# Idle products of ones around the conditioner and between factor pieces, and the last store in two halves

## The chip, the cores and the metric

The kernel runs as one program on the 8 cores of one Trainium2 chip, each core with its own 16 of the 128 batch rows. The cores do not talk to each other. The time is device microseconds of the slowest core, so one unlucky core sets it. Cores 0 to 3 are one die, 4 to 7 the other.

## The reference, cut to what matters

Per core: `x` is 16 sequences of 64 tokens of 256 features, `cond` is 16 rows of 256.

```python
# layer 0: a conditioner makes four low-rank factors per sequence (rank 8)
h = gelu(layernorm(cond) @ W1 + b1)          # (16, 256)
w = h @ W2 + b2                              # W2 is 256 x 8192, 8.4 MB
a1, bb1, a2, bb2 = split(w, 4)               # each (16, 256, 8)
y = gelu((x @ a1) @ bb1^T)
x = (y @ a2) @ bb2^T + x
# layer 1: film(rmsnorm(x)), attention within a sequence, residual
#          film(rmsnorm(x)), MLP 256 -> 1024 -> 256 with gelu, residual
```

## The kernel before

All work is written out by hand per engine, in order, with semaphores. x is held transposed, in NCH = 4 chunks of C = 256 tokens.

**Loads.** SyncE issues all loads at the start, in this order: `cond`, the first piece of W2, `head` (W1, vectors), `b2`, the other pieces of W2 with x after the fourth, then the FiLM, query/key and value/projection weights, and, after the first factor is finished, the MLP weights. W2 comes as 16 pieces `w2c_in[m][k][odd]` of 512 KB, four for each factor m.

**TensorE, conditioner.** L826: two transposes of the normalised cond (they need `ident_made` and `cond_step`). L843: the hidden products, 8 instructions, which need `ln_done`; that in turn needs `head_in`. L836, `factor_open`: the bias of a factor. L1062: a constant from the query and key biases into `ps_q[0]`. ScalarE's gelu turns the hidden sums into `hid`, which every `factor` piece reads.

**TensorE, factors.** `factor(m, k, odd)` (L891) waits for its piece of W2 and issues 8 MATMUL instructions. Four pieces make a factor; ScalarE evacuates it. `a_transpose` (L904), `to_rank` (L917), `order_b` (L926) and `from_rank` (L934) apply the factors to x. `keep_busy(n)` (L1054) issues n products of the 128x128 tile `ones_f` with itself into `ps_q[0]`, which nothing reads; each is two MATMUL instructions in the trace. Before the change it stands at three places between the pieces of factor 3, and once before the MLP. The last piece, `factor(3, 1, 1)`, is followed by `keep_busy(2)`, `order_b(1)`, `film_products(0)` (L947), `from_rank(1)`, and then the attention and the MLP (L818 to L820).

**GpSimd** fills `ident`, `sel`, `chunk_order`, the epsilons, `hid` and last `ones_f` by memsets, and makes the identity and selection matrices by three selects. **VectorE** waits for all seven memsets (`memset_done` 7) before it uses `ones_f` for `qb_rep` and `bias_cols`.

**The end.** The output leaves in four stores of 256 KB, each as soon as VectorE has written it (L734, `out_done`):

```python
            for p in range(NP):
                for d in range(KT):
                    sp.wait_ge(out_done, KT * p + d + 1)
                    sp.dma_start(out_d[p, d], out_sb[p][d]).then_inc(out_stored, 16)
            sp.wait_ge(out_stored, 16 * NP * KT)
```

Of the kernel before, what the change touches and what calls it, by code (L numbers as in the profile page):

```python
# [27 lines left out]
P = 128  # L28
D = 256
KT = D // P  # L30
# [10 lines left out]
NP = 2  # L41
# [12 lines left out]
def build_program(nc):  # L54
    def dram(name, shape, kind="ExternalInput"):
        return nc.dram_tensor(name, shape, F32, kind=kind).ap()
# [12 lines left out]
    out_d = dram("out_t", [NP, KT, P, W], kind="ExternalOutput")  # L69

    ctx = ExitStack()
    with ctx:
        def sb(name, shape, dt=F32):
            return ctx.enter_context(nc.sbuf_tensor(name, shape, dt))

        def sem(name):
            return ctx.enter_context(nc.semaphore(name))
# [4 lines left out]
        def w2c_sb(m):  # L82
            return stream[:, m, :].rearrange("p (k o g d) -> p k o g d", k=KT, o=2, g=R // 2)
# [4 lines left out]
        def later(m, at, *shape):  # L88
# [38 lines left out]
        ones_f = sb("ones_f", [P, P])  # L127
# [22 lines left out]
        out_sb = [[gz_all[:, PC * p:PC * (p + 1)].rearrange("p c k n -> p (c k n)")[:, d * W:(d + 1) * W] for d in range(KT)]  # L150
                  for p in range(NP)]
# [40 lines left out]
        ps_q = [ctx.enter_context(nc.psum_tensor(f"ps_q{n}", [P, BANK], F32)) for n in range(UR)]  # L192
# [33 lines left out]
        out_stored = sem("out_stored")  # L226

        memset_done = sem("memset_done")
        ident_made = sem("ident_made")
        sel_made = sem("sel_made")  # L230
        order_made = sem("order_made")
# [13 lines left out]
        const_done = sem("const_done")  # L245
# [57 lines left out]
        out_done = sem("out_done")  # L303
# [17 lines left out]
        def per_seq(ap):  # L321
            return ap.rearrange("p k (b t) -> p k b t", t=T)

        def of_film(f, which, c):

            return film[f][:, which, :, c * NB:(c + 1) * NB].unsqueeze(3).broadcast_to([P, KT, NB, T])
# [16 lines left out]
        @block.sync  # L343
        def _(sp):
            sp.dma_start(cond_sb[:, :], cond_d).then_inc(cond_in, 16)
            for m in range(4):
                for k in range(KT):
                    for odd in range(2):
                        sp.dma_start(w2c_sb(m)[:, k, odd], w2c_d[m, k, odd]).then_inc(w2c_in[m][k][odd], 16)  # L349
                        if (m, k, odd) == (0, 0, 0):  # L350
                            sp.dma_start(head_sb[:, :], rows_d).then_inc(head_in, 16)
                            sp.dma_start(b2_sb[:, :, :], b2_d).then_inc(b2_in, 16)
                if m == 0:
                    sp.dma_start(x_t[:, :, :, :], x_d).then_inc(x_in, 16)
            sp.dma_start(film_raw[0][:, :, :], film_d[0]).then_inc(film_in[0], 16)
            sp.dma_start(qk_sb[:, :, :, :], qk_d).then_inc(qk_in, 16)
            sp.dma_start(vp_in_sb[:, :, :, :], vp_d).then_inc(vp_in, 16)
            sp.wait_ge(factor_mm, 1)
            sp.dma_start(w1_raw, w1_d).then_inc(w1_in, 16)
            sp.dma_start(film_raw[1][:, :, :], film_d[1]).then_inc(film_in[1], 16)  # L360
            sp.dma_start(w2_raw, w2_d).then_inc(w2_in, 16)
            for p in range(NP):
                for d in range(KT):
                    sp.wait_ge(out_done, KT * p + d + 1)
                    sp.dma_start(out_d[p, d], out_sb[p][d]).then_inc(out_stored, 16)
            sp.wait_ge(out_stored, 16 * NP * KT)


        @block.gpsimd
        def _(pool):  # L370
            pool.memset(ident[:, :], 0.0).then_inc(memset_done, 1)
            pool.memset(sel[:, :], 0.0).then_inc(memset_done, 1)
            pool.memset(chunk_order[:, :], 0.0).then_inc(memset_done, 1)
            pool.memset(eps_ln[:, :], 1e-5).then_inc(memset_done, 1)
            pool.memset(eps_rms[:, :], 1e-6).then_inc(memset_done, 1)
            pool.wait_ge(memset_done, 5)
            pool.affine_select(out=ident[:, :], in_=ident[:, :], compare_op=ALU.not_equal, fill=1.0, base=0,
                               pattern=[[-1, P]], channel_multiplier=1).then_inc(ident_made, 1)

            pool.affine_select(out=sel[:, :], in_=sel[:, :], compare_op=ALU.not_equal, fill=1.0, base=0,  # L380
                               pattern=[[-1, R], [0, B]], channel_multiplier=1).then_inc(sel_made, 1)
            pool.affine_select(out=chunk_order[:, :].rearrange("p (c r b) -> p c r b", c=NCH, r=R),
                               in_=chunk_order[:, :].rearrange("p (c r b) -> p c r b", c=NCH, r=R),
                               compare_op=ALU.not_equal, fill=1.0, base=0, pattern=[[-NB, NCH], [-B, R], [-1, NB]],
                               channel_multiplier=1).then_inc(order_made, 1)
            pool.memset(hid[:, :, :, :], 0.0).then_inc(memset_done, 1)
            pool.memset(ones_f[:, :], 1.0).then_inc(memset_done, 1)

            def gain(f, c):

                if f == 0:
                    pool.wait_ge(x1_done, c + 1)
                else:
                    pool.wait_ge(x2_done, KT * (c + 1))
                pool.wait_ge(film_done[f], 2 * KT)
                to = (h1, h2)[f][c]
                pool.tensor_tensor(per_seq(to), per_seq(x1[c]), of_film(f, 0, c), ALU.mult).then_inc(gain_done[f], 1)  # L397

            pool.wait_ge(factor_mm, 4)
            for c in range(NCH):  # L400
                pool.memset(pt_sb[c][:, :, :], 0.0).then_inc(pt_cleared, 1)
            for f in range(2):
                for c in range(NCH):
                    gain(f, c)
# [3 lines left out]
        def _(act):  # L408
# [91 lines left out]
            def gelu_tile(n):  # L500
                p, j = MLP[n]
                act.wait_ge(u_mm, n + 1)
                if p == 0:
                    if n >= UR:
                        act.wait_ge(d_mm, n - UR + 1)
                    act.activation(gelu_hi[:, n % UR, :], u_slot[n % UR][:, :], ACT.Gelu,
                                   bias=cols["mlp_b1"][:, j:j + 1]).then_inc(gelu_hi_done, 1)
                if n >= UR:
                    act.wait_ge(gelu_lo_done, n - UR + 1)
                act.activation(gelu_f[:, n % UR, :], u_slot[n % UR][:, :], ACT.Gelu,  # L510
                               bias=cols["mlp_b1"][:, j:j + 1]).then_inc(gelu_done, 1)
# [72 lines left out]
            gelu_tile(13)  # L584
            gelu_tile(14)
            gelu_tile(15)


        @block.vector
        def _(dve):  # L590
# [12 lines left out]
                                  cols["ln_b"][:, k:k + 1], ALU.mult, ALU.add).then_inc(ln_done, 1)  # L603
            dve.wait_ge(ident_made, 1)
            dve.tensor_reduce(own_c[:, :], ident[:, :].rearrange("p (r b) -> p b r", b=NB), AX.X, ALU.add).then_inc(own_made, 1)
            dve.wait_ge(memset_done, 7)
            for k in range(KT):
                dve.tensor_scalar(qb_rep[:, k, :], ones_f[:, :], cols["q_b"][:, k:k + 1], None, ALU.mult).then_inc(derived, 1)
                for n, b in enumerate(("q_b", "k_b", "v_b")):
# [205 lines left out]
        def _(pe):  # L815
# [4 lines left out]
                return pe.matmul(outp, w_hi, r_lo, start=False, stop=stop)  # L820


            pe.wait_ge(ident_made, 1)
            pe.wait_ge(cond_step, 3)
            for k in range(KT):
# [3 lines left out]
            def factor_open(m):  # L829

                if m < 2:
                    pe.wait_ge(sel_made, 1)
                    pe.wait_ge(b2_in, 16)
                else:
                    pe.wait_ge(factor_out, m - 1)
                pe.matmul(factor_ps[m], sel[:, :], b2_sb[:, m, :], start=True, stop=False)  # L836


            pe.wait_ge(ln_done, KT)
            pe.wait_ge(head_in, 16)  # L840
            for j in range(KT):
                for k in range(KT):
                    last = pe.matmul(hidden_ps[:, j * B:(j + 1) * B], w1c_sb[:, k, j * P:(j + 1) * P], ln_t[:, k, :],  # L843
                                     start=(k == 0), stop=(k == KT - 1))
# [40 lines left out]
            def factor(m, k, odd):  # L885


                pe.wait_ge(w2c_in[m][k][odd], 16)
                ends = k == KT - 1 and odd == 1
                for g in range(R // 2):  # L890
                    last = pe.matmul(factor_ps[m][32 * g:32 * g + 32, :], hid[:, k, odd, :], w2c_sb(m)[:, k, odd, g, :],  # L891
                                     start=False, stop=ends)
                if ends:
                    last.then_inc(factor_mm, 1)
# [153 lines left out]
                last.then_inc(d_mm, 1)  # L1048


            def keep_busy(n):

                for _ in range(n):
                    pe.matmul(ps_q[0][:, 0:P], ones_f[:, :], ones_f[:, :], start=True, stop=True)  # L1054

            factor_open(0)
            factor_open(1)
            pe.wait_ge(hid_done, 2 * KT)
# [17 lines left out]
            factor(2, 0, 1)  # L1076
            factor(2, 1, 0)
            factor_open(3)
            factor(2, 1, 1)
            factor(3, 0, 0)  # L1080
            a_transpose(1)
            pe.wait_ge(const_done, 1)
            keep_busy(2)
            factor(3, 0, 1)
            to_rank(1)
# [126 lines left out]
```

## Time and profile before

| | us |
|---|---|
| median of three runs | 125.19 |
| lowest run | 124.51 |
| the profiled execution, its own time | 124.07 |
| its span on the slowest core (core 7) | 122.3 |
| spans of the eight cores | 120.0 to 122.3 |

The span runs from the first to the last instruction of a core. The profiled execution's time is 1.77 us more than its longest span.

### The profile page before, as it was taken

What the parts mean: (1) busy time and instruction counts of PE and PEld (TensorE: products, weight loads), DVE (VectorE), ACT (ScalarE), POOL (GpSimd) and SP (SyncE); (2) the same over time, 40 slices, a digit from 0 to 9 for tenths busy, and PEclk for the clock granted to TensorE, in tenths of its full rate; (3) what the DMA queues carried; (4) which work ended last, traced back from release to release, by engine and by line L of the source; (5) the groups of instructions that cost most, each with busy time, mean ns of one, the idle gap of its engine ahead of it and who ended that gap; (6) DMA issues with size and microseconds to landing.
All of it is one profiled execution on the core that took longest, in us unless ns stands there. A gap on an engine that the chain in (4) does not pass through costs nothing.

```text
span 122.3 us, 1896 instructions; the slowest of 8 cores (120.0 to 122.3 us)
## 1 busy us (share of the span) xinstructions
PE 108.5 (89%) x708; PEld 79.2 (65%) x708; DVE 59.5 (49%) x132; ACT 58.4 (48%) x124; POOL 13.2 (11%) x26
## 2 busy tenths in 40 slices
PE   0159969996999999999997999999999999999990
PEld 0057423341546768877786888788888888888860
DVE  1170011000111999758389999293486648262521
ACT  4502010037302789965658769694999044412000
POOL 7000000000003393000016003040000000000000
PEclk9999999999679999889999999999999999999999
DMA  2899999999999980000000000000000040000004
GB/s 84 225 280 322 301 339 331 330 339 352 350 324 350 339 301 21 5 5 0 0 0 0 5 0 0 0 0 0 0 0 0 5 172 0 0 0 0 3 0 172
DMA packets 4088, 15.15 MB, mean 124 GB/s; under 512 B 472, under 2 KB 488, under 8 KB 3696
## 3 DMA queue, kind: packets, MB, share of 16 engines
q1 hardware_dynamic: 4080, 15.04, 37.4%
q8 instruction: 5, 0.08, 0.2%
q14 instruction: 3, 0.02, 0.1%
HBM read 13.99 MB, written 1.05 MB: 123 GB/s over the span
## 4 chain that ended last, share of the span: by engine, by line
PE 70%; DMA 16%; SPq 8%; DVE 3%; issue 1%
DMA stream<-cond_w 16%; SPq L349 6%; PE ps_q L990 6%; PE ps_c L974 6%; PE ps_q L818 6%; PE ps_q L820 6%; PE ps_q L819 6%; PE ps_c L818 6%; PE ps_c L819 6%; PE ps_c L820 6%; PE ps_q L852 3%; PE ps_c L1015 2%; PE ps_c L962 2%; PE ps_q L1054 2%; PE ps_q L891 2%; PE ps_c L1000 2%
## 5 line engine op out<-in xcount | busy, mean ns | idle before, releaser
L510 ACT ACTIVATE x_sb<-ps_q,head_sb 128x512 f32<-128x512 f32 x16 | 11.0, 689 | 11.4 <-PE ps_q L820 11.4
L725 DVE TENSOR_TENSOR gelu_lo<-x_sb,gelu_hi 128x512 fp32r<-128x512 f32 x16 | 11.6, 724 | 7.1 <-ACT x_sb L510 6.1
L397 POOL TENSOR_TENSOR stream<-stream,film_sb 128x512 f32<-128x512 f32 x8 | 10.0, 1265 | 34.5 <-DVE stream L715 30.6
L891 PE MATMUL ps_q<-stream,hid 128*32 128x256 f32 x128 | 12.8, 528 | 1.0 <-DMA stream<-cond_w 1.0
L818 PE MATMUL ps_q<-h_hi,w_hi 128*128 128x512 f32 x32 | 13.0, 405 | 0.0
L820 PE MATMUL ps_q<-h_lo,w_hi 128*128 128x512 f32 x32 | 12.5, 391 | 0.0
L819 PE MATMUL ps_q<-h_hi,w_lo 128*128 128x512 f32 x32 | 12.5, 390 | 0.0
L820 PE MATMUL ps_c<-gelu_lo,w_hi 128*128 128x512 f32 x32 | 12.4, 389 | 0.0
L818 PE MATMUL ps_c<-gelu_hi,w_hi 128*128 128x512 f32 x32 | 12.4, 389 | 0.0
L819 PE MATMUL ps_c<-gelu_hi,w_lo 128*128 128x512 f32 x32 | 12.4, 389 | 0.0
L891 PEld LDWEIGHTS ps_q<-stream,hid 128*32 128x32 f32 x128 | 4.3, 143 | 7.3 <-issue 4.5
L630 DVE COPY a_sb<-ps_c 128x256 f32<-128x256 f32 x2 | 0.8, 424 | 16.2 <-PE ps_c L904 16.2
L990 PE MATMUL ps_q<-vp_sb,stream 128*128 128x257 f32 x32 | 8.2, 399 | 0.0
L974 PE MATMUL ps_c<-stream,g_sb 128*128 128x256 f32 x32 | 8.2, 400 | 0.0
L674 DVE TENSOR_TENSOR stream<-stream,film_sb 128x512 f32<-128x512 f32 x8 | 7.0, 873 | 0.3
L436 ACT ACTIVATE b_rows<-ps_q 128x256 f32<-128x256 f32 x2 | 0.8, 383 | 13.1 <-PE ps_q L891 13.1
L974 PEld LDWEIGHTS ps_c<-stream,g_sb 128*128 128x128 f32 x32 | 6.2, 197 | 1.1 <-issue 0.2
L820 PEld LDWEIGHTS ps_q<-h_lo,w_hi 128*128 128x128 f32 x32 | 6.0, 188 | 1.3
L722 DVE CAST gelu_hi<-x_sb 128x512 fp32r<-128x512 f32 x8 | 3.4, 428 | 7.1 <-PE ps_c L820 5.1
L820 PEld LDWEIGHTS ps_c<-gelu_lo,w_hi 128*128 128x128 f32 x32 | 6.0, 188 | 1.3
L818 PEld LDWEIGHTS ps_c<-gelu_hi,w_hi 128*128 128x128 f32 x32 | 6.0, 188 | 1.3
L819 PEld LDWEIGHTS ps_c<-gelu_hi,w_lo 128*128 128x128 f32 x32 | 6.0, 188 | 1.2
(128 smaller groups left out, 182.6 us busy)
## 6 DMA issues: line engine op xcount, KB each, us to landing
stream<-cond_w SPq DMA_DIRECT2D x16, 512.0 KB, 16.0
stream<-mlp_w SPq DMA_DIRECT2D x2, 1024.0 KB, 21.0
x_sb<-x_t SPq DMA_DIRECT2D x1, 1024.0 KB, 12.5
film_raw<-film SPq DMA_DIRECT2D x2, 512.0 KB, 19.1
out_t<-gz SPq DMA_DIRECT2D x4, 256.0 KB, 2.1
qk_sb<-qk_t SPq DMA_DIRECT2D x1, 512.0 KB, 19.0
vp_in_sb<-v_t_proj SPq DMA_DIRECT2D x1, 512.0 KB, 19.1
head_sb<-cond_head SPq DMA_DIRECT2D x1, 306.0 KB, 5.3
```

Of the source, the lines that this page charges most:

```text
L349: sp.dma_start(w2c_sb(m)[:, k, odd], w2c_d[m, k, odd]).then_inc(w2c_in[m][k][odd], 16)
L397: pool.tensor_tensor(per_seq(to), per_seq(x1[c]), of_film(f, 0, c), ALU.mult).then_inc(gain_done[f], 1)
L510: act.activation(gelu_f[:, n % UR, :], u_slot[n % UR][:, :], ACT.Gelu, bias=cols["mlp_b1"][:, j:j + 1]).then_inc(gelu_done, 1)
L674: dve.tensor_tensor(per_seq(h), per_seq(h), of_film(n, 1, c), ALU.add).then_inc(h_done[n], 1)
L725: dve.tensor_tensor(gelu_lo[:, n % UR, :], gelu_f[:, n % UR, :], f32(gelu_hi[:, n % UR, :]), ALU.subtract).then_inc(gelu_lo_done, 1)
L818: pe.matmul(outp, w_hi, r_hi, start=start, stop=False)
L819: pe.matmul(outp, w_lo, r_hi, start=False, stop=False)
L820: return pe.matmul(outp, w_hi, r_lo, start=False, stop=stop)
L852: last = pe.matmul(half(ps, d), lhs[:, j, d * P:(d + 1) * P], rhs[:, j, :], start=(j == 0), stop=(j == KT - 1))
L891: last = pe.matmul(factor_ps[m][32 * g:32 * g + 32, :], hid[:, k, odd, :], w2c_sb(m)[:, k, odd, g, :], start=False, stop=ends)
L974: last = pe.matmul(half(ps_c[c], e), g_sb[:, k, e * P:(e + 1) * P], h1[c][:, k, :], start=(k == 0), stop=(k == KT - 1))
L990: last = pe.matmul(v_ps[c][j], h1[c][:, k, j * P:(j + 1) * P], vp_sb[:, k, :], start=(k == 0), stop=(k == KT - 1))
```

## The change

It has four parts. The memset of `ones_f` becomes GpSimd's first instruction, with a semaphore of its own, `ones_made`. `keep_busy(6)` is put in twice around the conditioner: once at TensorE's very start, and once behind the wait for `ln_done` and ahead of the hidden products. `keep_busy(2)` is put in twice more between factor pieces, before and after `factor(2, 1, 1)`; the wait for `const_done` moves up with them. The last of the four stores is cut into partitions 0 to 63, issued by SyncE, and 64 to 127, issued by ScalarE.

```diff
@@ sync
+                    rows = slice(0, P // 2) if (p, d) == (NP - 1, KT - 1) else slice(0, P)
+                    sp.dma_start(out_d[p, d, rows], out_sb[p][d][rows]).then_inc(out_stored, 16)
+            sp.wait_ge(out_stored, 16 * (NP * KT + 1))
@@ gpsimd
+            pool.memset(ones_f[:, :], 1.0).then_inc(ones_made, 1)
             pool.memset(ident[:, :], 0.0).then_inc(memset_done, 1)
...
             pool.memset(hid[:, :, :, :], 0.0).then_inc(memset_done, 1)
-            pool.memset(ones_f[:, :], 1.0).then_inc(memset_done, 1)
@@ scalar
             gelu_tile(15)
+            act.wait_ge(out_done, NP * KT)
+            act.dma_start(out_d[NP - 1, KT - 1, P // 2:], out_sb[NP - 1][KT - 1][P // 2:]).then_inc(out_stored, 16)
@@ vector
-            dve.wait_ge(memset_done, 7)
+            dve.wait_ge(ones_made, 1)
@@ tensor
+            pe.wait_ge(ones_made, 1)
+            keep_busy(6)
             pe.wait_ge(ident_made, 1)
             pe.wait_ge(cond_step, 3)
...
             pe.wait_ge(ln_done, KT)
+            keep_busy(6)
             pe.wait_ge(head_in, 16)
...
             factor_open(3)
+            pe.wait_ge(const_done, 1)
+            keep_busy(2)
             factor(2, 1, 1)
+            keep_busy(2)
             factor(3, 0, 0)
             a_transpose(1)
-            pe.wait_ge(const_done, 1)
             keep_busy(2)
```

## Rows read from the trace of the kernel before

**Rows 1.** The page, section 2: granted TensorE clock in 40 slices, core 7.

```profile
PEclk9999999999679999889999999999999999999999
```

**Rows 2.** All cores: span and mean granted clock.

```profile
core 1: 121.3 us, clock 0.998
...
core 5: 121.4 us, clock 0.994
...
core 7: 122.3 us, clock 0.979
```

**Rows 3.** Timeline of TensorE, core 7: start, duration, instruction, count, idle before.

```profile
4.33 0.36 PE L826 MATMUL ps_q<-ident,cond_n 16*128 16x16 f32 x2 [4.33 <-DVE cond_n L597]
7.48 1.89 PE L843 MATMUL ps_q<-ln_t,head_sb 128*128 128x16 f32 x8 [2.78 <-DVE ln_t L602]
...
12.24 3.64 PE L891 MATMUL ps_q<-stream,hid 128*32 128x256 f32 x32
...
24.75 0.70 PE L926 MATMUL ps_c<-b_rows,chunk_order 128*128 128x256 f32 x2 [0.50 <-ACT b_rows L436]
...
30.58 0.64 PE L891 MATMUL ps_q<-stream,hid 128*32 128x256 f32 x8 [0.64 <-DMA stream<-cond_w]
...
31.42 0.95 PE L1054 MATMUL ps_q<-ones_f 128*128 128x128 f32 x4
32.30 1.08 PE L891 MATMUL ps_q<-stream,hid 128*32 128x256 f32 x8
...
37.86 0.64 PE L947 MATMUL ps_q<-film_raw,head_sb 128*32 128x128 f32 x16
```

**Rows 4.** Timeline of VectorE, core 7, the normalised cond.

```profile
6.93 0.49 DVE L602 TENSOR_SCALAR ln_t<-ps_q,head_sb 128x16 f32<-128x16 f32 x2 [2.74 <-DMA head_sb<-cond_head]
```

**Rows 5.** Timeline of TensorE, core 1.

```profile
8.48 1.89 PE L843 MATMUL ps_q<-ln_t,head_sb 128*128 128x16 f32 x8 [3.40 <-DVE ln_t L602]
...
17.39 0.69 PE L904 MATMUL ps_c<-chunk_order,a_rows 128*128 128x128 f32 x2 [0.51 <-ACT a_rows L436]
...
21.61 3.64 PE L891 MATMUL ps_q<-stream,hid 128*32 128x256 f32 x32
25.75 0.70 PE L926 MATMUL ps_c<-b_rows,chunk_order 128*128 128x256 f32 x2 [0.50 <-ACT b_rows L436]
26.38 0.64 PE L891 MATMUL ps_q<-stream,hid 128*32 128x256 f32 x8
26.95 1.15 PE L934 MATMUL ps_c<-y_sb,b_sb 32*128 32x256 f32 x16
...
35.78 0.71 PE L1054 MATMUL ps_q<-ones_f 128*128 128x128 f32 x4
36.35 0.70 PE L926 MATMUL ps_c<-b_rows,chunk_order 128*128 128x256 f32 x2
36.98 0.64 PE L947 MATMUL ps_q<-film_raw,head_sb 128*32 128x128 f32 x16
```

**Rows 6.** Busy time of TensorE, core 1: stretch, length, busy, clock, DMA share, GB/s.

```profile
25.70:37.00 11.30, 10.49 (x119) 1.00 1.01 351
```

**Rows 7.** Busy time of all engines, core 1, the rest of the kernel.

```profile
50.00:116.00 66.00, 65.09 (x382) 53.72 (x381) 43.02 (x88) 40.35 (x88) 4.93 (x4) 1.00 0.03 9
```

**Rows 8.** Timeline of TensorE, core 0.

```profile
16.02 0.44 PE L904 MATMUL ps_c<-chunk_order,a_rows 128*128 128x128 f32 x2 [0.50 <-ACT a_rows L436]
...
18.60 1.07 PE L891 MATMUL ps_q<-stream,hid 128*32 128x256 f32 x16
...
22.12 0.64 PE L891 MATMUL ps_q<-stream,hid 128*32 128x256 f32 x8 [0.65 <-DMA stream<-cond_w]
23.26 1.22 PE L926 MATMUL ps_c<-b_rows,chunk_order 128*128 128x256 f32 x2 [0.50 <-ACT b_rows L436]
```

**Rows 9.** Timeline of core 7, SyncE's last two stores.

```profile
119.17 1.01 SPq L365 DMA_DIRECT2D out_t<-gz  x2
```

**Rows 10.** The stores: time of one issue in ns, time to landing.

```profile
L365 SPq DMA_DIRECT2D out_t<-gz x4: 332/338/348, 97.4 to 119.8; - x4
...
DMA to landing us min/median/max: 2.1/2.1/2.1
```

**Rows 11.** Busy time of all engines, core 7, during the stores.

```profile
120.50:121.00 0.50, 0.00 (x0) 0.00 (x0) 0.00 (x0) 0.00 (x0) 0.00 (x0) 1.00 0.99 377
```

More of the change, by code:

```diff
@@ L228, in build_program @@
         memset_done = sem("memset_done")
+        ones_made = sem("ones_made")
         ident_made = sem("ident_made")
@@ L364, in _ @@
                     sp.wait_ge(out_done, KT * p + d + 1)
-                    sp.dma_start(out_d[p, d], out_sb[p][d]).then_inc(out_stored, 16)
-            sp.wait_ge(out_stored, 16 * NP * KT)
+                    rows = slice(0, P // 2) if (p, d) == (NP - 1, KT - 1) else slice(0, P)
+                    sp.dma_start(out_d[p, d, rows], out_sb[p][d][rows]).then_inc(out_stored, 16)
+            sp.wait_ge(out_stored, 16 * (NP * KT + 1))
         @block.gpsimd
         def _(pool):
+            pool.memset(ones_f[:, :], 1.0).then_inc(ones_made, 1)
             pool.memset(ident[:, :], 0.0).then_inc(memset_done, 1)
@@ L820, in three, with keep_busy @@
                 return pe.matmul(outp, w_hi, r_lo, start=False, stop=stop)
+            def keep_busy(n):
+                for _ in range(n):
+                    pe.matmul(ps_q[0][:, 0:P], ones_f[:, :], ones_f[:, :], start=True, stop=True)
+            pe.wait_ge(ones_made, 1)
+            keep_busy(6)
             pe.wait_ge(ident_made, 1)
@@ L1048, in down @@
                 last.then_inc(d_mm, 1)
-            def keep_busy(n):
-                for _ in range(n):
-                    pe.matmul(ps_q[0][:, 0:P], ones_f[:, :], ones_f[:, :], start=True, stop=True)
             factor_open(0)
```

## The prediction

> **What bounds the kernel now.** I read the spans of the cores first, then TensorE's timelines up to 40 us, then the stretches by busy time, then the stores. The profiled execution took 124.07 us, 1.77 more than core 7's span of 122.3; the median of the runs shown is 125.19. Cores 1 and 5 needed 121.3 and 121.4 [rows 2], so about 0.9 us of the time is core 7's own misfortune, and the rest is common.
>
> After the last factor piece TensorE is full: from 50 to 116 us core 1 has 65.09 us of matmul in 66 [rows 7]. Nothing of the change lies there. Before it, the sixteen pieces of W2 come in at the DMA's pace, 351 GB/s with the DMA engines full [rows 6], and a core whose TensorE is ahead waits for them: core 7 waited 0.64 us for a piece at 30.58 [rows 3], core 0 0.65 at 22.12 [rows 8]. So the end is set by when `film_products(0)` can start, and it starts at the later of the loads and TensorE's own work: 36.98 on core 1, 37.86 on core 7 [rows 3, 5]. From there to the end of the span both take the same, 84.3 and 84.4 us (121.3 less 36.98, 122.3 less 37.86).
>
> TensorE's own work depends on its clock, and here the clock row misleads: it reads full from the start [rows 1]. The durations say otherwise. The first 32 factor instructions take 3.64 us [rows 3], 0.114 each, where later 8 of them take 0.57 (26.38 to 26.95), 0.071 each [rows 5]. The pair at L904 takes 0.44 us on core 0 and 0.69 on core 1 [rows 5, 8]. So TensorE starts at 1.2 GHz on all cores. Four cores (0, 3, 4, 5) reach 2.4 GHz around L904, right behind the first 32 factor instructions; the other four only behind the second 32, at L926, 24.75 on core 7 and 25.75 on core 1 (0.70 us for the pair, against 1.22 on core 0, which had fallen back after its waits for pieces) [rows 3, 5, 8]. Core 7 falls back too, after its wait at 30.58, and the slices at 31 to 35 us read 6 and 7 [rows 1, 3]: this is its 0.9 us.
>
> **Part 1, the ones first, and six products at the start.** GpSimd's first work is done within the first microsecond and the identity comes one memset later, while the transposes start at 4.33 [rows 3]. Six idle products: the four instructions of two products take 0.88 us at 1.2 GHz (31.42 to 32.30) [rows 3], so 0.44 each and 2.64 for six. They run from about 1.1 to 3.7 us and are hidden ahead of the transposes. If they overran by half a microsecond it would still cost nothing: the result of the transposes waits for `head`, which ended a 2.74 us idle of VectorE at 6.93 [rows 4]. Zero.
>
> **Part 2, six products behind `ln_done`.** These stand on the path. Nothing covers them: the hidden products could start at 7.48 on core 7 and 8.48 on core 1 [rows 3, 5], and ScalarE's gelu and all factor pieces follow from them. At 1.2 GHz they cost 2.64 us. The transposes before them are 4.3 to 4.7, with 2.78 us of idle between [rows 3], so I expect the low clock here; at 2.4 GHz two products take 0.57 (35.78 to 36.35) [rows 5] and six 1.7. Bounds: 1.7 and 2.64; I take 2.64. Where it goes: on a core that is ahead of the loads it is swallowed by them, on a core that is not it reaches the end.
>
> **Part 3, four more products between the pieces.** At 2.4 GHz twice 0.57, 1.14 us. On a core that waits for pieces anyway they fill the wait and cost at most 0.1 each; on a late core they are all on the path. The moved wait for `const_done` is free: that constant is made before the first piece. What they buy is the clock of a core such as 7, up to its 0.9 us.
>
> **The sum on the late core.** Take core 1, which got `head` late and its clock late. Delay 2.64 + 1.14 = 3.78. Against it stands TensorE's idle time from 25.7 to 37.0, which is 11.30 less 10.49, 0.81 us [rows 6]: the loads do not move, so this idle closes first. `film_products(0)` starts 2.97 later, at about 39.95, the span is 121.3 + 2.97 = 124.3, and with the 1.77 the time is 126.0. Core 7, with `head` a microsecond earlier, would be late by the same 3.78, less 1.09 of idle and clock: it ends earlier than core 1. A core that rises early, such as 0, has the slack: its factor-1 pieces waited for loads. Afterwards TensorE's 0.91 us of idle between 50 and 116 [rows 7] could give something back, if what it waits for does not move along; it is VectorE's work on TensorE's own products, so I take none, and keep 0.9 for the range.
>
> **Part 4, the store in halves.** Both last stores are issued within 1.01 us from 119.17 [rows 9], each takes 0.34 to issue and 2.1 to land [rows 10]. Between 120.5 and 121 the DMA engines are busy 0.99 of the time with 377 GB/s [rows 11]: the last store's bytes queue behind those of the one before, and two halves are the same bytes. ScalarE's issue runs beside SyncE's, so one half does not wait for the other. Zero; the bounds are one issue either way, -0.34 to +0.34. ScalarE has nothing queued behind this wait. The Trainium skill, "DMA: Bandwidth & Descriptors", "Rules for kernel authors", says of two transfers to disjoint partition halves "Don't bother — they serialize". The row of the full DMA engines agrees, and by that rule this part is worth nothing as well.
>
> **Rival 1: the idle products bring the clock up early.** If dense products of ones count like factor pieces, every core is at 2.4 GHz by L904 or before. Then core 1 does as core 0 did: from L904 to the next L891 2.58 us (16.02 to 18.60) instead of 4.22 (17.39 to 21.61), and the second 32 instructions in 4 x 0.57 = 2.28 instead of 3.6 [rows 5, 8]. It regains 1.64 + 1.3 = 2.9 us, more than the 2.64, and every core comes to the loads in time. What is left is 0.3 us of part 3, and core 7 loses its fall. Slowest core 121.4 to 121.7, time 123.2 to 123.5. For it: products of full 128x128 tiles, back to back. Against it: TensorE on core 7 worked without a break from 7.48 to 15.9 and was still low, so work of any kind is not enough [rows 3, 5]. The Trainium skill, "TensorE: Matmul & The Clock Gate", "What's actually happening", says that "the default state is throttled, and activity releases the throttle". By that rule this rival is how it comes out; the trace agrees only in part, as half of the cores stayed low through eight busy microseconds.
>
> **Rival 2, slower: the late core stays at 1.2 GHz past L926.** Shifting all work by 2.64 us shifts where the clock rises. If on one of the eight cores it misses the second factor too, `order_b(0)` takes 0.5 us more (1.22 against 0.70), `from_rank(0)` about one more (it takes 1.15 at 2.4 GHz), and the three next pieces 0.3 each [rows 3, 5, 8]: 2.4 us on top, 128.4. It decides if the pair at L926 reads about 1.2 us on the slowest core.
>
> **Rival 3: the change does nothing that a measurement can tell.** The six on the path are swallowed since on most executions the late cores rise behind the first pieces, as 0, 3, 4 and 5 did; but one core still falls or lags by half a microsecond or so: 124.3. It is the half-way case between the forecast and rival 1.
>
> **Chances.** Forecast (125.2 to 126.6) 0.45; rival 1 (to 123.7) 0.22; rival 3 (123.7 to 125.2) 0.18; rival 2 and worse 0.15. A measurement of this kernel tells about 2%, 2.5 us, from no change. Against the median of 125.19, faster by over 2% means below 122.7, which only rival 1 with all its bounds reaches: 0.05. Slower by over 2% means above 127.7, or 2% above whatever the kernel before does beside it: 0.18. Within: 0.77. The range, 123.1 to 127.8, leaves out the best end of rival 1 and most of rival 2.
>
> **What would show it.** The transposes still start near 4.3. The first L1054 group in front of L843 lasts 2.6 us, with L843 at 10.1 to 11.1. The L904 pair reads 0.69 on some cores, later by 2.6; on them L947 starts near 39 to 40 and not 37, and no wait for a W2 piece is left. On cores at 2.4 GHz by L904, L947 starts at 36.4 to 37.4 as before. The DMA engines are full in the last microsecond before landing, which still takes 2.1 from issue. Wrong, if the six products on the path take 1.7 us, or L891 starts its first 32 at the fast spacing: then rival 1. Wrong also if the loads arrive later than in this trace, which would hide the delay.

## The result and the profile after

The changed kernel takes 126.1 us (median of four runs, 125.9 to 126.1) against 124.85 for the kernel before in the same measurement: ratio 1.0107, 95% interval 1.0064 to 1.0150. It is slower by 1.3 us, clear of noise and less than 2%. The prediction said 126.0 and no change by the 2% bound. Ratios and spans here are those of undisturbed executions; the profiles of two experiments (without the six, and with twelve) are of a slower one, in which one core ended at 124.3 and 124.0 us, and the medians in us are of all runs. The number of the prediction was right; one of its terms was wrong, and another error of the same size stood against it.

The spans of the cores, first. Three cores reach the slowest time, and they differ in mean clock from the rest:

```profile
core 0: 122.8 us, clock 1.000
...
core 2: 124.2 us, clock 0.914
core 3: 124.3 us, clock 0.929
core 4: 122.5 us, clock 1.000
core 5: 124.3 us, clock 0.944
```

Core 2 is the late core of the forecast. Its TensorE timeline (start, duration, instruction, count, idle before), to be read beside [rows 5]:

```profile
0.99 2.93 PE L830 MATMUL ps_q<-ones_f 128*128 128x128 f32 x12 [0.99 <-POOL ones_f L373]
4.20 0.27 PE L837 MATMUL ps_q<-ident,cond_n 16*128 16x16 f32 x2 [0.28 <-DVE cond_n L601]
8.53 2.93 PE L830 MATMUL ps_q<-ones_f 128*128 128x128 f32 x12 [4.07 <-DVE ln_t L606]
11.25 1.73 PE L855 MATMUL ps_q<-ln_t,head_sb 128*128 128x16 f32 x8
...
15.85 3.64 PE L903 MATMUL ps_q<-stream,hid 128*32 128x256 f32 x32
20.00 0.69 PE L916 MATMUL ps_c<-chunk_order,a_rows 128*128 128x128 f32 x2 [0.50 <-ACT a_rows L438]
...
28.36 0.70 PE L938 MATMUL ps_c<-b_rows,chunk_order 128*128 128x256 f32 x2 [0.51 <-ACT b_rows L438]
...
32.26 0.71 PE L830 MATMUL ps_q<-ones_f 128*128 128x128 f32 x4
32.90 0.64 PE L903 MATMUL ps_q<-stream,hid 128*32 128x256 f32 x8
33.47 0.71 PE L830 MATMUL ps_q<-ones_f 128*128 128x128 f32 x4
34.12 0.64 PE L903 MATMUL ps_q<-stream,hid 128*32 128x256 f32 x8
...
39.78 0.64 PE L959 MATMUL ps_q<-film_raw,head_sb 128*32 128x128 f32 x16
```

The first group is over at 3.9 and costs nothing. The second moves the hidden products from 8.53 to 11.25, 2.72 us. The pair of L916 (L904 before) still reads 0.69, so the clock is low behind the first 32 factor instructions. The two new pairs between pieces take 0.64 and 0.65 us to the next instruction (32.26 to 32.90, 33.47 to 34.12). No wait for a piece of W2 is left on this core, and `film_products(0)` starts at 39.78, against 36.98 and 37.86 in [rows 3, 5].

Core 5 gets as late in another way:

```profile
14.23 3.64 PE L903 MATMUL ps_q<-stream,hid 128*32 128x256 f32 x32
18.37 0.44 PE L916 MATMUL ps_c<-chunk_order,a_rows 128*128 128x128 f32 x2 [0.50 <-ACT a_rows L438]
...
29.79 0.64 PE L903 MATMUL ps_q<-stream,hid 128*32 128x256 f32 x8 [1.91 <-DMA stream<-cond_w]
...
32.38 1.22 PE L830 MATMUL ps_q<-ones_f 128*128 128x128 f32 x4
33.53 1.08 PE L903 MATMUL ps_q<-stream,hid 128*32 128x256 f32 x8
...
40.00 0.65 PE L959 MATMUL ps_q<-film_raw,head_sb 128*32 128x128 f32 x16
```

It was at 2.4 GHz in time, waited 1.91 us for a piece, and fell back at about 32 us. There the new fillers are issued at 1.2 GHz: the pair at 32.38 takes 1.15 us to the next instruction. Core 3 had the fast clock before its first factor piece, was slow again behind a wait of 1.31 us for x (at 17.17), waited another 1.56 us for a piece of W2 (at 23.96), and came to L959 at 39.70.

The cores with slack did not come out quite as the prediction said. Cores 0, 1, 4 and 7 started `film_products(0)` at 37.96 to 38.08 us, where it had 36.4 to 37.4.

The end of the kernel, core 5: SyncE's last two stores, then the half on ScalarE (from its own row: issue in ns, landing in us), then the busy time of all engines by stretches (the last two columns are DMA share and GB/s):

```profile
120.49 1.21 SPq L367 DMA_DIRECT2D out_t<-gz  x2
...
L590 ACTq DMA_DIRECT2D out_t<-gz x1: 561/561/561, 121.2 to 121.2; - x1
...
DMA to landing us min/median/max: 2.8/2.8/2.8
```

```profile
121.50:122.00 0.50, 0.00 (x0) 0.00 (x0) 0.00 (x0) 0.00 (x0) 0.00 (x0) 1.00 0.98 377
122.00:122.50 0.50, 0.00 (x0) 0.00 (x0) 0.00 (x0) 0.00 (x0) 0.00 (x0) 1.00 0.37 94
122.50:123.00 0.50, 0.00 (x0) 0.00 (x0) 0.00 (x0) 0.00 (x0) 0.00 (x0) 1.00 0.98 180
123.00:123.50 0.50, 0.00 (x0) 0.00 (x0) 0.00 (x0) 0.00 (x0) 0.00 (x0) 1.00 0.75 271
```

Against [rows 9 to 11]: an issue of 0.56 where it took 0.34, 2.8 us to landing where it took 2.1, and a hole at 122.0 to 122.5 in what had been one unbroken stream. And bytes moved more slowly even where the engines were full: 180 GB/s at a share of 0.98 from 122.5 to 123.0, where the whole store had 377 at 0.99. VectorE's last two writes, core 5 here and core 7 before:

```profile
119.71 1.43 DVE L738 SCALAR_TENSOR_TENSOR gz<-ps_c,head_sb,stream 128x512 f32<-128x512 f32 x2 [3.47 <-PE ps_c L824]
```

```profile
118.39 1.43 DVE L734 SCALAR_TENSOR_TENSOR gz<-ps_c,head_sb,stream 128x512 f32<-128x512 f32 x2 [3.47 <-PE ps_c L820]
```

From the end of the last write (121.14) to the end of the span are 3.16 us; on core 7 before it was 2.48 (119.82 to 122.3).

One thing in the trace of before had been missed. [rows 1] shows it, with two 8s at 49 to 55 us. On cores 4 to 7 the granted clock fell to about 0.81 between 50 and 56 us, here core 7 (busy time, clock, DMA share, GB/s):

```profile
50.00:52.00 2.00, 2.00 (x9) 0.84 0.03 8
52.00:54.00 2.00, 2.00 (x22) 0.81 0.03 8
54.00:56.00 2.00, 2.00 (x18) 0.89 0.00 0
```

From `film_products(0)` to VectorE's last write core 7 took 81.96 us with it; in every trace of this study the cores that nothing holds up take 81.12 to 81.15, the changed kernel's core 5 among them (40.00 to 121.14). So the trace before held 0.8 us on core 7 that had nothing to do with the place of the change, and the changed kernel's profile, at 1.00 in this stretch, did not.

### The profile page after: what moved, and what is told of

Read it like the earlier page. It is cut to its first block, busy times and chain, and to the rows that moved or that the text cites. A ratio compares the mean times of both kernels' runs of the same rounds, so it can differ in the third digit from the quotient of the medians.

```text
span 124.3 us, 1960 instructions; the slowest of 8 cores (122.5 to 124.3 us)
## 1 busy us (share of the span) xinstructions
PE 110.6 (89%) x740; PEld 83.5 (67%) x740; DVE 59.5 (48%) x132; ACT 58.4 (47%) x124; POOL 13.2 (11%) x26
## 4 chain that ended last, share of the span: by engine, by line
PE 71%; DMA 17%; SPq 6%; DVE 3%; issue 1%
DMA stream<-cond_w 17%; PE ps_q L822 6%; PE ps_q L1002 6%; PE ps_q L824 6%; PE ps_c L986 6%; PE ps_q L823 6%; PE ps_c L824 6%; PE ps_c L823 6%; PE ps_c L822 6%; SPq L350 5%; PE ps_q L830 3%; PE ps_q L903 3%; PE ps_q L864 3%; PE ps_c L1027 2%; PE ps_c L974 2%; PE ps_c L1012 2%
## 5 line engine op out<-in xcount | busy, mean ns | idle before, releaser
L903 PE MATMUL ps_q<-stream,hid 128*32 128x256 f32 x128 | 11.5, 470 | 3.2 <-DMA stream<-cond_w 3.2
L830 PE MATMUL ps_q<-ones_f 128*128 128x128 f32 x48 | 10.2, 368 | 3.7 <-DVE ln_t L606 2.7
L830 PEld LDWEIGHTS ps_q<-ones_f 128*128 128x128 f32 x48 | 8.5, 263 | 5.6 <-DVE ln_t L606 2.8
L903 PEld LDWEIGHTS ps_q<-stream,hid 128*32 128x32 f32 x128 | 3.6, 125 | 7.7 <-DMA stream<-cond_w 4.9
L822 PEld LDWEIGHTS ps_q<-h_hi,w_hi 128*128 128x128 f32 x32 | 6.0, 188 | 1.2
```

What stands on the lines that cost most here:

```text
L822: pe.matmul(outp, w_hi, r_hi, start=start, stop=False)
```

## The experiments

The theories after the result: A, the six products behind `ln_done` carry the loss and the store is free, as predicted. B, the store carries half of it. All ratios are against the kernel before on the same chip, with 95% intervals. "Slowest span" is the median of the slowest core's span; for the kernel before it was 122.1 to 122.3 in these measurements, and 124.3 for the changed kernel. In the excerpts the source lines shift by a few from kernel to kernel; the operands tell the instruction.

### The store alone

```diff
 (kernel before)
+                    rows = slice(0, P // 2) if (p, d) == (NP - 1, KT - 1) else slice(0, P)
+                    sp.dma_start(out_d[p, d, rows], out_sb[p][d][rows]).then_inc(out_stored, 16)
...
+            act.wait_ge(out_done, NP * KT)
+            act.dma_start(out_d[NP - 1, KT - 1, P // 2:], out_sb[NP - 1][KT - 1][P // 2:]).then_inc(out_stored, 16)
```

> The kernel before with the last store in halves on two queues and nothing else. Theory A (the six products behind ln_done carry the loss, the store is free as predicted): 0.0 us, ratio 1.000, and from VectorE's last write to the end of the span 2.5 us as in the trace of before. Theory B (the store lost time, as in the trace after the change, where that stretch is 3.16 us on core 5 against 2.47 on core 7 before): +0.65 us, ratio 1.005, ScalarE's half lands about 2.8 us after issue.

Measured: 125.08 us, ratio 1.0052 (1.0018 to 1.0087), slowest span 123.15, that is 0.95 more. From VectorE's last write to the end the eight cores took 3.06 to 3.33 us. Theory B holds, and the forecast's zero for the store is refuted.

### Everything but the store

```diff
 (changed kernel)
-                    rows = slice(0, P // 2) if (p, d) == (NP - 1, KT - 1) else slice(0, P)
-                    sp.dma_start(out_d[p, d, rows], out_sb[p][d][rows]).then_inc(out_stored, 16)
+                    sp.dma_start(out_d[p, d], out_sb[p][d]).then_inc(out_stored, 16)
...
-            act.wait_ge(out_done, NP * KT)
-            act.dma_start(out_d[NP - 1, KT - 1, P // 2:], out_sb[NP - 1][KT - 1][P // 2:]).then_inc(out_stored, 16)
```

> All idle products of the change, with the last store whole on SyncE. Theory A (products on the path carry the loss): as the changed kernel, +1.3 us on before, ratio 1.010. Theory B (the store carries half of it): +0.6 us, ratio 1.005, and 2.5 us from VectorE's last write to the end.

Measured: 125.24 us, ratio 1.0040 (0.9999 to 1.0080), slowest span 123.3, 1.1 more than before. The end is back at 2.42 to 2.63 us. The idle products are thus worth the other half of the loss, though this interval alone just touches 1; 0.52% and 0.40% make 0.92%, against 1.07% for the whole change, within the intervals. In the trace, cores 0, 3 and 7 come to `film_products(0)` at 39.73, 39.26 and 39.44, the others at 37.3 to 38.3.

### The six behind `ln_done` alone

```diff
 (kernel before, ones_f first)
             pe.wait_ge(ln_done, KT)
+            keep_busy(6)
```

> The kernel before with the six idle products behind ln_done alone. Theory A (they stand on the path of a core whose clock rises late): such a core starts film_products(0) 1.8 us later (2.64 less 0.81 of idle), ratio 1.008 to 1.015. Rival (dense products bring the clock to 2.4 GHz early, so the delay is paid back and the loads set the end): ratio 1.000, no core with L904's pair at 0.69 us.

Measured: 124.14 us, ratio 0.9984 (0.9951 to 1.0017), slowest span 122.3. Both expectations fail as written. There was a late core, so the rival's way is not what happened; and it cost nothing, so theory A's ratio is not either. The late core, number 4:

```profile
8.76 2.93 PE L827 MATMUL ps_q<-ones_f 128*128 128x128 f32 x12 [3.83 <-DVE ln_t L603]
...
20.23 0.69 PE L911 MATMUL ps_c<-chunk_order,a_rows 128*128 128x128 f32 x2 [0.50 <-ACT a_rows L437]
...
38.68 0.65 PE L954 MATMUL ps_q<-film_raw,head_sb 128*32 128x128 f32 x16
```

It starts `film_products(0)` at 38.68, 1.70 us behind core 1 of [rows 5], where the sum said 1.83 (2.64 less 0.81). Counted from the normalised cond, 8.76 here and 8.48 there, the six cost it 1.42: its first factor piece starts 2.56 us later (16.08 against 13.24, less the 0.28), and no wait is left behind it, which gives back 1.14 (22.60 us to `film_products(0)` in place of 23.74). Its span is 122.3. But 122.2 to 122.3 is where the slowest core of the kernel before ends anyway. In its one trace the grounds on core 7 were a fall of the clock behind a wait and the stretch at 0.81; for its other executions they are not known. A core that is late by 1.4 us beside a good one is level with the usual worst one.

### Without the six behind `ln_done`

```diff
 (changed kernel, one store)
             pe.wait_ge(ln_done, KT)
-            keep_busy(6)
```

> The changed kernel without the six products behind ln_done and with one store: six at the start, two more pairs between pieces. Theory A: ratio 0.995 to 1.003, the late cores start film_products(0) near 37 to 38 us, only part 3's 1.14 us less 0.81 of idle is left on them. Rival (the pieces' fillers cost as much as the six): ratio 1.007 or more.

Measured: 124.19 us, ratio 0.9995 (0.9962 to 1.0028), slowest span 122.3, as theory A expected. In its trace the cores whose L904 pair read 0.69, 4, 5 and 6, came to `film_products(0)` at 36.9 to 37.5. Core 0 had risen, fell back and came at 40.54, with the fillers at 1.2 GHz; only in this one of twelve runs did the slowest core end beyond 123.3. So removing the six heals it, and having the six alone does no harm. This called for theory C: the slack is used once.

### The fillers between pieces alone

```diff
 (kernel before, ones_f first)
+            pe.wait_ge(const_done, 1)
+            keep_busy(2)
             factor(2, 1, 1)
+            keep_busy(2)
             factor(3, 0, 0)
             a_transpose(1)
-            pe.wait_ge(const_done, 1)
```

> The kernel before with the two more pairs of idle products around factor(2, 1, 1) alone (ones first, one store). Theory C (slack is used once: the loads leave late cores about 0.8 us of idle, so either the six or the pieces' fillers fit into it, but not both): ratio 0.997 to 1.003. Rival (the fillers by themselves keep the clock and win): below 0.995, with no core falling back behind its waits at 28 to 31 us.

Measured: 124.09 us, ratio 0.9983 (0.9940 to 1.0026). Free, and no gain. Cores 0, 2, 4 and 5, whose L904 pair read 0.69, had next to no wait for a piece left (0, 0, 0.27 and 0.18 us) and came to L947 at 37.7, 37.5, 38.2 and 36.6.

### The six and the fillers, nothing else

```diff
 (changed kernel, one store)
-            pe.wait_ge(ones_made, 1)
-            keep_busy(6)
             pe.wait_ge(ident_made, 1)
```

> The six behind ln_done and the fillers between pieces together, without the six at the start and with one store. Theory C (interaction of these two): ratio 1.005 to 1.011, as the run with all idle products and one store (1.004), slowest core's film_products(0) at 39.4 to 39.9 us. Rival (the six at the start is what costs, by what it does to the clock): ratio 1.000.

Measured: 125.48 us, ratio 1.0072 (1.0024 to 1.0120), slowest span 123.5. The six at the start play no part in the loss. Its late core 4:

```profile
8.48 2.93 PE L827 MATMUL ps_q<-ones_f 128*128 128x128 f32 x12 [3.93 <-DVE ln_t L603]
...
19.95 0.69 PE L911 MATMUL ps_c<-chunk_order,a_rows 128*128 128x128 f32 x2 [0.51 <-ACT a_rows L437]
...
39.71 0.64 PE L954 MATMUL ps_q<-film_raw,head_sb 128*32 128x128 f32 x16
```

39.71 against 38.68 with the six alone is 1.03 us, but this core's normalised cond came 0.28 earlier (8.48 against 8.76), so the two pairs cost 1.31, where their price was put at 1.14. Theory C's ratio and times hold, its reason only in part: the six alone are more than the idle time can take, they leave the late core 1.4 us later, and still the kernel is no slower. What holds is that each of the two edits leaves the late core no later than the usual worst one (122.3), and the pair of them puts it beyond (123.4).

### The whole last store on ScalarE, and both halves on SyncE

```diff
 (kernel before; whole store on ScalarE)
-                    sp.dma_start(out_d[p, d], out_sb[p][d]).then_inc(out_stored, 16)
+                    if (p, d) != (NP - 1, KT - 1):
+                        sp.dma_start(out_d[p, d], out_sb[p][d]).then_inc(out_stored, 16)
...
+            act.wait_ge(out_done, NP * KT)
+            act.dma_start(out_d[NP - 1, KT - 1], out_sb[NP - 1][KT - 1]).then_inc(out_stored, 16)
...
 (kernel before; both halves on SyncE)
-                    sp.dma_start(out_d[p, d], out_sb[p][d]).then_inc(out_stored, 16)
+                    halves = [slice(0, P // 2), slice(P // 2, P)] if (p, d) == (NP - 1, KT - 1) else [slice(0, P)]
+                    for rows in halves:
+                        sp.dma_start(out_d[p, d, rows], out_sb[p][d][rows]).then_inc(out_stored, 16)
```

> The kernel before with the last store whole, but issued by ScalarE. Theory Q (a first DMA on ScalarE's own queue is slow: it issues in 0.56 us and lands in 2.8): +0.5 to +0.9 us, 3.0 to 3.4 us from VectorE's last write to the end. Theory H (two halves in flight beside each other are what is slow): +0.0 to +0.2 us, 2.5 to 2.7 us to the end.

> The kernel before with the last store in the same two halves, both issued by SyncE. Theory Q (the other queue costs): +0.34 us for one more issue, 2.8 us from VectorE's last write to the end. Theory H (halves as such cost): +0.7 us or more, 3.1 us and more to the end.

Measured, whole on ScalarE: ratio 1.0018 (0.9960 to 1.0076), 2.52 to 2.64 us from VectorE's last write to the end on all eight cores. Halves on SyncE: ratio 1.0086 (1.0036 to 1.0136), 3.31 to 3.39 us. The issues (min, median, max in ns), first the whole store on ScalarE, core 2; then SyncE's last three, core 7, which are the whole store before the halves (333) and the two halves:

```profile
L589 ACTq DMA_DIRECT2D out_t<-gz x1: 369/369/369, 120.5 to 120.5; - x1
```

```profile
L367 SPq DMA_DIRECT2D out_t<-gz x3: 333/534/572, 119.8 to 121.0; - x3
```

Theory H holds by the ends: moving the whole store to ScalarE leaves them as they were, and the halves lengthen them on either queue. The times alone do not clear ScalarE's queue, as the interval of the first ratio reaches from 0.4% faster to 0.8% slower, and the median of its twelve runs was 125.52 us against 124.66. A whole store issues in 0.33 to 0.37 us on either queue, apart from single ones of an earlier pair on SyncE that took 0.43 to 0.50; a half issues in 0.53 to 0.59. One rival is untested: that it is the number of transfers that costs and not the 64 partitions of each, which a cut by columns would tell.

### Twelve behind `ln_done`

```diff
 (kernel before, ones_f first)
             pe.wait_ge(ln_done, KT)
+            keep_busy(12)
```

> The kernel before with twelve idle products behind ln_done in place of six. Theory D (each costs a late core 0.44 us once the idle of 0.8 us is used up): late cores start film_products(0) 2.6 us later than with six, at 41 us or so, ratio 1.018 to 1.022. Rival (twelve are enough to bring every core to 2.4 GHz ahead of the first factor piece, so no core is late twice): 5.3 us at 1.2 GHz or less, then all pieces fast, film_products(0) at 37 to 38.5 us on every core, ratio 0.998 to 1.005.

Measured: 124.07 us, ratio 0.9997 (0.9961 to 1.0032), slowest span 122.2. The ratio is the rival's: double the products on the path cost nothing. Core 0 in its trace:

```profile
8.84 4.41 PE L827 MATMUL ps_q<-ones_f 128*128 128x128 f32 x24 [4.25 <-DVE ln_t L603]
13.09 0.96 PE L850 MATMUL ps_q<-ln_t,head_sb 128*128 128x16 f32 x8
...
15.57 1.93 PE L898 MATMUL ps_q<-stream,hid 128*32 128x256 f32 x32
18.01 0.44 PE L911 MATMUL ps_c<-chunk_order,a_rows 128*128 128x128 f32 x2 [0.50 <-ACT a_rows L437]
...
37.41 0.64 PE L954 MATMUL ps_q<-film_raw,head_sb 128*32 128x128 f32 x16
```

On this core twelve take 4.25 us, not 5.3: the clock rises among them. The hidden products take 0.96 us in place of 1.89 and the first 32 factor instructions 1.93 in place of 3.64. On all eight cores the hidden products take 0.96 to 1.11 us, so every core has the fast clock there; but only some had it early among the twelve (on cores 2, 3, 5 and 7 the group still lasts 5.2 to 5.3 us), and cores 1, 2, 3, 5 and 7 lost it again within the first 32 factor instructions (3.37, 2.64, 2.71, 2.77 and 2.84 us). So the rival's "all pieces fast" did not come about. Its `film_products(0)` did on seven cores, at 37.4 to 38.2; core 4 waited 2.38 us for a piece, fell back and came at 40.25. The cores that fell back early, 2 and 5, needed 29.5 to 29.6 us from the normalised cond to `film_products(0)`, no more than the late core did with six (29.9): the hidden products, the biases and part of the first factor run fast there and give back what the second six cost. Rival 1 of the prediction was right in that the products raise the clock; with six it was up before the first factor piece on only one or two cores of eight in each of the four traces that have them.

### The idle products where TensorE waits anyway

```diff
 (changed kernel, one store; once with and once without the two pairs between pieces)
             last.then_inc(cond_turned, 1)
...
+            keep_busy(5)
             pe.wait_ge(ln_done, KT)
-            keep_busy(6)
```

> Idle products where TensorE waits anyway: six at the start, five between the transposes and the wait for ln_done (4.7 to 6.9 us), the two more pairs between pieces, one store. Theory E (off the path they cost nothing and some cores reach 2.4 GHz by 10 us): ratio 0.993 to 1.000, hidden products start at 7.1 to 9 us as before. Rival (the fast clock is lost again during the hidden products, the biases and the constant, so nothing is gained): 0.998 to 1.002 with the first 32 factor instructions still at 3.64 us on most cores.

> The same without the two more pairs between pieces. Theory E: ratio 0.993 to 0.999, best of all runs. Rival: 0.998 to 1.002, and cores still fall back at 22 to 31 us behind their waits for pieces.

Measured: 124.39 us, ratio 1.0004 (0.9966 to 1.0043) with the pairs between pieces; 124.02 us, ratio 1.0008 (0.9973 to 1.0043) without. Nothing lost and nothing won, as the rival said. Core 1 of the second shows how the early rise is lost:

```profile
0.99 2.93 PE L827 MATMUL ps_q<-ones_f 128*128 128x128 f32 x12 [0.99 <-POOL ones_f L372]
4.22 0.31 PE L834 MATMUL ps_q<-ident,cond_n 16*128 16x16 f32 x2 [0.29 <-DVE cond_n L598]
4.46 1.38 PE L827 MATMUL ps_q<-ones_f 128*128 128x128 f32 x10
7.17 1.38 PE L852 MATMUL ps_q<-ln_t,head_sb 128*128 128x16 f32 x8 [1.33 <-DVE ln_t L603]
8.49 2.07 PE L844 MATMUL ps_q<-b_sb,sel 8*128 8x256 f32 x4
```

On this core and on core 3 the six at the start brought the clock up at about 4.3 us, and ten instructions take 1.38 and 1.42 us; on the other six they take 2.50. After an idle of 1.33 us and the beginning of the hidden products it is low again: L844 (L836 before) takes 2.07, as on a core that never rose.

No version ran faster than the kernel before, so none is proposed.

## Why the prediction came out as it did

**The late core: right in its mechanism, each term off by a little.** Core 2 after is read beside core 1 before, from the normalised cond at 8.53 and 8.48. The six were priced at 2.64 us and took 2.72, of which the faster hidden products behind them gave back 0.16. The two pairs were priced at 1.14, by a pair in front of `order_b`; in front of a factor piece they took 1.29. The waits that closed were put at 0.81, by busy time, and gave back 1.14. In all the core was 2.75 us later, where the forecast had 2.97: it put `film_products(0)` at 39.95, and it started at 39.78 there, at 39.7 in the two kernels with one store. The row of the pair at L904 told such a core from the others, as named in the prediction.

**Part 1: right.** Done at 3.9 us, ahead of transposes at 4.2 to 4.7; the kernels with and without it do not differ in the loss.

**Part 4, the store: wrong.** The forecast had zero with bounds of 0.34 us either way. It cost 0.65 us by the ratio of times (1.0052) and up to 0.95 by the spans, outside the bounds. The step that failed is "two halves are the same bytes": it held for the bytes and not for their rate, and the issue of a half was priced by the row of a whole store. An issue took 0.53 to 0.59 us for 0.34, which is 0.2 us of the loss at most; ScalarE's half landed after 2.7 to 3.0 us for 2.1, with the engines full at 180 GB/s for 377. The Trainium skill, "DMA: Bandwidth & Descriptors", "Rules for kernel authors", says that transfers to disjoint partition halves serialize and advises one 128-partition transfer. The advice agrees with the runs; but that the halves share the engines explains only that nothing is gained, and here about 0.7 us was lost. The sign that the prediction named, a landing of 2.1 us from issue, did not show.

**The rest of the kernel: an error in the baseline.** The prediction said that from `film_products(0)` to the end cores 1 and 7 take the same, 84.3 and 84.4 us, and carried that over. The true figure without a disturbance is 81.13 + 2.5 = 83.6; core 7 had 0.8 us from the granted clock of 0.81 in it, core 1 0.7, of which 0.51 is a wait for a load at 45.75. That the two agreed was chance. The clock row showed core 7's part, as two 8s in [rows 1], and the prediction read only the 6 and the 7 before them. So the sum of the forecast was 39.95 + 81.86 + 2.46 = 124.27, and what happened on core 2 was 39.78 + 81.12 + 3.30 = 124.20 (on core 5, late for another reason, 40.00 + 81.14 + 3.16 = 124.30): 0.7 us too much in the middle and 0.8 too little at the end. The exact number is luck; the two errors cancelled.

**Which core is slowest: too narrow.** The sum compared the late core with its own span before, 121.3. It should have been compared with the slowest of eight, 122.2 to 122.3 in the median. The prediction did count to the span of the late core, so its number holds, but part by part it would have said that the six alone cost a per cent or more, and they cost nothing (0.9984), as did the fillers alone (0.9983). The loss of the idle products is in having both.

**The rivals.** Rival 1, the clock coming up early, took place in the changed kernel on cores 1 and 3, which reached the first factor piece at the fast spacing, but a core that is early waits for W2 and can fall back (core 3), and with six products it is not every core. Rival 2 did not occur as told: every core without the fast clock at L904 had it at L926. Its sign, 1.22 us for the pair at L926, stood on core 3, one of the slowest, but that core had risen early and fallen back, and with its slack used up it ended level with the forecast's late core, not 2.4 us behind it. Rival 3's time was not reached.

**What stays open.** In the profiled execution after the change the last piece of W2 was met at 36.2 to 36.3 us by the cores that waited for it, in that of before at 35.0 to 35.3. In the other kernels' traces this varies from 34.7 to 36.2 whatever the edit, so it is taken as chance, but it was not isolated. Whether it is the 64 partitions or the second transfer that makes the halves slow was not taken apart either.

## What to carry to other kernels

When the slowest of eight cores sets the time, an edit's cost is not its delay on one core but how far it pushes that core beyond the usual worst one; two edits that are each free can then cost together. Idle products that lift the clock must be enough to lift it on every core, and here the lift was lost again on most cores in the waits, the light instructions and the first factor behind them; and where the loads set the pace behind them the gained clock buys nothing. Keep a last store of this size in one transfer over all partitions, and price a transfer by the row of one with the same shape.

## What the runs showed of the hardware that had not been expected

- A store of 64 partitions (128 KB) took 0.53 to 0.59 us to issue, one of 128 partitions (256 KB) 0.33 to 0.37 with single exceptions up to 0.50, on SyncE and on ScalarE alike. The halves moved 180 GB/s at a DMA share of 0.98, the whole store 377 at 0.99. With the two halves the end took 3.06 to 3.48 us, with one store 2.39 to 2.64, on any queue.
- The granted clock in the records reads 1.00 from the start of the span while the spacing of the instructions shows 1.2 GHz, until a change is recorded: on core 0 of the changed kernel it reads 1.00 from 8 to 20 us, and the first 32 factor instructions at 16.20 take 3.64 us.
- Cores 4 to 7 had a granted clock down to 0.81 between 50 and 56 us in one execution of dense work, at a cost of 0.8 to 1.0 us each; in the traces of the twelve other kernels none did in that stretch.
- Idle products of ones raise the clock: on the quickest cores twelve of them took 4.25 us in place of 5.3, and the hidden products behind them were fast on all eight (0.96 to 1.11 us), but on five the clock fell again within the first 32 factor instructions. A rise at 4.3 us was lost again by 8.5, behind a wait of 1.33 us and the hidden products of 16 columns.
